# Record scatters that wait for one exponential each, and routing ahead of the shared expert, in an attention and mixture-of-experts kernel

## The chip, the cores and the metric

The kernel runs on one core of a Trainium2 chip. The metric is the time of the kernel on the device in microseconds (us), smaller is better. Traces show the engines of the core by short names: PE is TensorE (matrix products), PEld its weight loads, DVE is VectorE, ACT is ScalarE, POOL is GpSimd, SP is SyncE, which here only issues DMAs.

## The reference

The input is 8 batches of 512 tokens with 128 features. Each batch goes through attention of 16 heads of 8 features, a layer norm, a mixture of 64 experts (8 for each token, 128 places for each expert) with a shared expert beside it, and a second layer norm.

```python
def attention(x):                              # x: (8, 512, 128)
    xh = x.reshape(B, T, 16, 8)
    xc = xh - jnp.mean(xh, axis=1, keepdims=True)
    corr = softmax(jnp.einsum('bthd,bThd->bhtT', xc, xc), axis=-1)
    return jnp.einsum('bhtT,bThd->bthd', corr, xh).reshape(B, T, D)

def route(x):                                  # 8 groups of 8 experts, the best 4 groups stay
    scores = sigmoid(x @ gate_weight.T)
    sfc = scores + e_bias
    group_scores = top_k(sfc.reshape(T, 8, 8), 2)[0].sum(-1)
    topk_idx = top_k(where(in_best_4_groups, sfc, 0.0), 8)[1]
    topk_w = scores[topk_idx]; return topk_idx, 2.5 * topk_w / topk_w.sum()

def moe(x):                                    # an expert takes its first 128 tokens, the rest is dropped
    ye = (silu(xe @ w1.T) * (xe @ w3.T)) @ w2.T      # xe: (64, 128, 128), the tokens by expert
    shared = silu(x @ shared_gate.T) * (x @ shared_up.T) @ shared_down.T
    return segment_sum(weights * ye, token) + shared

x = layernorm(x + attention(x))
x = layernorm(x + moe(x))
```

## The kernel before, in words

**Attention.** The program has no loop: `iterations` writes out eight batches one behind the other. A batch is 16 slots, and each slot has two exponentials, so a batch has 32 (`CHUNKS`), numbered n = 0 to 31 here. For each, `score` (line 651) has TensorE make a block of 128 x 1024 scores in one of two halves of the PSUM tile S and raise the semaphore `scored`. ScalarE waits for it, takes the exponential into E, which is the upper half of the tile `large` (line 891), and raises `exp_done`. TensorE may write a half of S again once the exponential before last is done, so the two engines hand the halves back and forth. Between two scores, `weigh` (line 665) multiplies E with the values into PV; after each quarter of the heads ScalarE copies PV to OT (`copy_quad`, line 876), TensorE turns it (`turn_quad`, line 675), and VectorE divides it into O (`leave`, lines 1037 and 1040).

**What rides along.** While batch b is attended, batch b+1 is prepared (`prep_...`: the transposes `lr0` to `lr7`, line 569, which VectorE or ScalarE copies into LR, lines 1157 and 869) and batch b-1 is finished (`post_...`): its layer norm x1, its transpose `xt` (line 583), the router's product `logits` (line 598), the shared expert's products `gate`, `up` and `down` (lines 592, 604 and 611), the places of tokens within experts `pos` (lines 621 and 623) and `totals`. These jobs of TensorE share two PSUM banks M. The tables `SLOT_OF` and `BANK` say in which slot and bank each job stands. A job waits until the bank's last user has read it, and as every engine works in program order, the scores behind a waiting job wait too. ScalarE's share of the work is placed by `EXP_SLOT` and the like, VectorE's by the order of calls in its `batch`. At its end stand `post_scores` to `post_pos`, which end with `index` (line 1300), the rows of the record table that each token is written to.

**The scatters.** When `index` of a batch is ready, GpSimd writes the batch's records (the normed token, the weights and the token's number, 193 floats) to the table `records` in DRAM: `scatter` (line 495) issues 32 indirect DMAs of 128 rows. A scatter waits only for the one three before it to land. From the last scatter on, SP loads the records of four experts at a time, TensorE runs the experts, and GpSimd adds their rows into `sums` (line 513).

**The head of a batch.** TensorE and VectorE read a flag there and branch around a slow path (`row_maxima`) that these inputs do not take.

Of the kernel before, what the change touches and what calls it, by code (L numbers as in the profile page):

```python
# [14 lines left out]
BATCHES, TOKENS, DIM = 8, 512, 128  # L15
# [30 lines left out]
QUADS = HEADS // QUAD  # L46
UNITS = 2 * QUADS
SLOTS_PER_BATCH = 2 * UNITS
CHUNKS = 2 * HEADS


BANK = {"mean0": 1, "mean1": 1, **{f"mean{q}": 0 for q in range(2, BATCHES)}, "lr0": 0, "lr1": 1, "xt": 0, "gate": 1, "logits": 0, "up": 0, "lr2": 1, "down": 0, "lr3": 1,
        "most": 1, "pos": 0, "lr4": 1, "totals": 0, "lr5": 1, "lr6": 0, "lr7": 1}
SLOT_OF = {"mean1": 0, "lr0": 3, "lr1": 4, **{f"mean{q}": q + 2 for q in range(2, BATCHES)}, "xt": 5, "logits": 6, "gate": 6, "up": 7, "lr2": 9, "down": 9, "lr3": 11,
           "most": 12, "pos": 12, "lr4": 13, "totals": 13, "lr5": 14, "lr6": 15, "lr7": 15}


NORM_SLOT, X1T_SLOT, EXP_SLOT, SIGMOID_SLOT = 3, 5, 6, 7

ACT_TAKES = {3: 11, 6: 15}  # L60

AHEAD = 3

COPY_SLOT = {0: 7, 1: 10, 2: 14, 3: 2}
TURN_SLOT = {0: 8, 1: 10, 2: 14, 3: 2}
PREP_JOBS = [name for name in SLOT_OF if name == "most" or name.startswith("lr")]
FIRST_JOBS = [name for name in SLOT_OF if name in PREP_JOBS or name.startswith("mean")]
MID_JOBS = [name for name in SLOT_OF if not name.startswith("mean")]
POST_JOBS = ["xt", "logits", "gate", "up", "down", "pos", "totals"]
WEIGHT_JOBS = EXPERTS // 4 + EXPERTS // 8  # L70
PHASES = {"prologue": ["mean0", "most"], "first": FIRST_JOBS, "mid": MID_JOBS, "last": POST_JOBS, "epilogue": POST_JOBS}
RUNS = {"prologue": 1, "first": 1, "mid": BATCHES - 2, "last": 1, "epilogue": 1}
# [2 lines left out]
              "square", "norms", "largest", "spread", "slow", "neg_small", "shift"]  # L75
POST_STEPS = (["y"] + [f"stats{i}" for i in range(4)] + [f"moments{i}" for i in range(4)]
              + ["veps", "r2", "vr2", "corr", "rstd", "number"] + [f"x1_{i}" for i in range(4)]
              + ["g1", "s1", "scores", "sfc", "hi4", "lo4", "hi2", "t2", "u2", "lo2", "hi1", "t1", "u1",
                 "lo1", "gs", "ge", "gt", "geL", "beats", "rank", "keep", "tmp", "tmp0"]
              + [f"top{i}" for i in range(4)] + [f"rest{i}" for i in range(4)]  # L80
              + ["mask", "maskb", "wsel", "wsum", "wsum2", "wrec", "recw",
# [6 lines left out]
def post_norm_block(nc, x, gate_w, e_bias, w1, w2, w3, s_gate, s_up, s_down, out):  # L88
    with ExitStack() as ctx:
# [70 lines left out]
        scores = sb("scores", [P, TILES * EXPERTS])  # L160
# [205 lines left out]
        def record_of(p):  # L366

            return recs[p % 2], indices[p % 2]

        def scatters_before(p, way):  # L370

            return 16 * len(range(way, TILES * TOP, AHEAD)) * (p // 2)
# [79 lines left out]
        def _(pool):  # L452
# [33 lines left out]
            def scatter(p):  # L486

                rec, index = record_of(p)
                wait(pool, post, post_at(p, "index"))
                for i in range(TILES):  # L490
                    for k in range(TOP):
                        n = i * TOP + k
                        landed = scattered[p % 2][n % AHEAD]
                        wait(pool, landed, scatters_before(p, n % AHEAD) + 16 * (n // AHEAD))
                        pool.indirect_dma_start(  # L495
                            records, bass.IndirectOffsetOnAxis(ap=index[:, i * TOP + k:i * TOP + k + 1], axis=0),
                            rec[:, i, :], None, bounds_check=last_slot, oob_is_err=False).then_inc(landed, 16)
# [331 lines left out]
        def _(act):  # L829
# [41 lines left out]
            def copy_quad(b, g):  # L871

                wait_next(act, unit_weighed, UNITS * b + 2 * g + 2)
                if not isinstance(b, int) or b > 0 or g > 0:
                    wait_next(act, quad_turned, QUADS * b + g)
                nc.scalar.copy(OT[:, :], PV[g % 2][:, :]).then_inc(quad_copied, 1)  # L876

            def batch(phase, b):

                wait(act, exp_done, b * CHUNKS)  # L880
                wait(act, prep, prep_at(b, "shift"))
                nc.scalar.copy(shift_now[:, :], shift[:, bass.ds(b, 1)]).then_inc(shift_taken, 1)
                wait(act, shift_taken, b + 1)
                for slot in range(SLOTS_PER_BATCH):
                    u = slot // 2
                    for i in range(2 * (slot % 2), 2 * (slot % 2) + 2):
                        n = QUAD * u + i
                        if i == 0 and (u >= 2 or not isinstance(b, int) or b > 0):
                            wait(act, unit_weighed, b * UNITS + u - 1)
                        wait_next(act, scored, b * CHUNKS + n + 1)  # L890
                        nc.scalar.activation(E[:, u % 2, 2 * (i // 2):2 * (i // 2) + 2, i % 2, :],  # L891
                                             S[:, 2 * (n % 2):2 * (n % 2) + 2, :], ACT.Exp,
                                             bias=shift_now[:, :]).then_inc(exp_done, 1)
                        if i % 2 == 0:
# [3 lines left out]
                            if slot == COPY_SLOT[QUADS - 1] and phase != "first":  # L898
                                copy_quad(b - 1, QUADS - 1)
# [12 lines left out]
                    if phase != "first":  # L912
                        if slot == EXP_SLOT:
                            exp_logits(phase, b, b - 1)
                            exp_gate(phase, b, b - 1)
# [16 lines left out]
            copy_quad(BATCHES - 1, QUADS - 1)  # L932
            norm_start(BATCHES - 1)
            copy_x1T("epilogue", BATCHES)
            exp_gate("epilogue", BATCHES, BATCHES - 1)
            exp_logits("epilogue", BATCHES, BATCHES - 1)
            gate_sigmoid(BATCHES - 1)


# [69 lines left out]
        def _(dve):  # L1009
# [172 lines left out]
            def post_shared_h(phase, b, p, t):  # L1182
                wait(dve, act_post, act_post_at(p, "gate_sigmoid"))
                bank, n = job(phase, b, "gate")
                v.tensor_tensor(sg[:, :], M[bank][:, :], eg[:, :], ALU.mult).then_inc(read[bank], 1)
                wait(dve, read[bank], n + 1)
# [121 lines left out]
            def batch(phase, b):  # L1308
# [33 lines left out]
                if with_post:  # L1342
                    post_top(p, t)
                    post_shared_out(phase, b, p)
                    post_record(p, t)
                leave(b, 1)
                if with_prep:
                    take_most(phase, b, q)
                if with_post:
                    post_pos(phase, b, p, t)  # L1350
                if with_prep:
                    take_turned(phase, b, 4)
                if with_post:
                    post_totals(phase, b, p)
                if with_prep:
# [46 lines left out]
            wait(dve, pv_read, QUADS * BATCHES)  # L1402
            post_norm(p, t)
            post_x1(p, t)
            post_shared("epilogue", BATCHES, p, t)
            post_scores("epilogue", BATCHES, p, t)
            post_shared_h("epilogue", BATCHES, p, t)
            post_groups(p, t)
            post_top(p, t)
            post_shared_out("epilogue", BATCHES, p)  # L1410
            post_record(p, t)
            post_pos("epilogue", BATCHES, p, t)
            post_totals("epilogue", BATCHES, p)
            v.memset(w2bd, 0.0).then_inc(w2_cleared, 1)  # L1414
            dve.wait_ge(w2_cleared, 1)
# [101 lines left out]
```

## Time and profile before

| what | value |
|---|---|
| time, median of 3 runs | 839.75 us (836.62 to 840.13) |
| the profiled execution, its own time | 837.62 us |
| its span, first to last instruction | 835.7 us |
| mean clock granted to TensorE | 0.729 of full speed |
| attention, first to last exponential | 20.05 to 575.0 us |
| GpSimd's record scatters, first and last issue | 103.10 and 662.18 us |
| the experts and the sums, up to the last store | from 663 to 835.7 us |

Busy time counts an engine from the start to the end of its instructions. In a timeline the bracket behind a row says how long the engine had been idle and whose signal ended that; "remote" stands for a signal that the trace can't tie to an instruction that had just ended, and "issue" for idle time that ended by nothing the trace shows.

### The profile page before, as it was taken

The page shows a single profiled execution, that of the slowest core. Times are in us where ns is not written, and L with a number is a line of the kernel's source. Part 1 is how long each engine was busy: PE and PEld are TensorE (multiplying, and loading weights), DVE is VectorE, ACT ScalarE, POOL GpSimd, SP SyncE. Part 2 cuts the span into 40 slices and gives each one's busy share as a digit, 9 for nine tenths or more (in the row PEclk, how much of TensorE's full clock was granted, in tenths as well). Part 3 has the DMA queues.
Part 4 walks back from the last instruction along what each step waited for, and adds up shares of the span by engine and source line. Part 5 has one row for each costly group of instructions (what it writes and reads, how often), then busy time and mean ns, then how long its engine had stood idle before and what let it go on. Part 6 is the DMA issues. An engine that isn't in the chain of part 4 may idle for free.

```text
span 835.7 us, 8680 instructions
## 1 busy us (share of the span) xinstructions
PE 451.0 (54%) x2948; PEld 202.0 (24%) x2948; DVE 346.2 (41%) x1133; ACT 385.6 (46%) x515; POOL 372.1 (45%) x401
## 2 busy tenths in 40 slices
PE   4998941772396149526921992295315266665400
PEld 4332310220132013102300230021213155554300
DVE  5425830561176037404820570155444134434336
ACT  2889951771395149516920882295101132222107
POOL 2000077037305710670176027504737528888856
PEclk9899995895598569756965895598556557667655
DMA  3999510000000000000000000000000135654378
GB/s 101 221 260 224 140 61 16 1 19 9 5 1 20 4 0 14 5 4 1 15 4 1 1 15 3 1 1 15 2 14 1 44 96 93 94 77 52 35 180 241
DMA packets 83123, 43.64 MB, mean 52 GB/s; under 512 B 13319, under 2 KB 82707, under 8 KB 83072
## 3 DMA queue, kind: packets, MB, share of 16 engines
q1 hardware_dynamic: 61568, 36.18, 17.3%
q0 software_dynamic: 21504, 6.81, 7.2%
q8 instruction: 29, 0.48, 0.2%
q14 instruction: 22, 0.18, 0.1%
HBM read 21.27 MB, written 44.40 MB: 79 GB/s over the span
## 4 chain that ended last, share of the span: by engine, by line
PE 29%; another core or an unknown queue 23%; ACT 20%; issue 12%; DVE 11%; POOL 3%; DMA 1%; SPq 0%; ACTq 0%; DVEq 0%; POOLq 0%
ACT large L891 13%; PE PV L665 8%; PE S L651 6%; POOL sums L513 3%; PE S L788 3%; PE M L803 3%; PE M L569 2%; ACT OT L876 2%; PE PV L675 2%; PE M L770 1%; PE M L557 1%; ACT LR L869 1%; DVE large L1414 1%; PE PV L797 1%
## 5 line engine op out<-in xcount | busy, mean ns | idle before, releaser
L495 POOL DMA_INDIRECT records<-rec,index x256 | 250.7, 979 | 406.7 <-DVE index L1300 330.5
L891 ACT ACTIVATE large<-S,shift_now 128x1024 f32<-128x1024 f32 x256 | 277.3, 1121 | 225.6 <-remote 175.6
L651 PE MATMUL S<-LR 64*128 64x512 bf16 x512 | 108.9, 425 | 195.8 <-ACT large L891 110.1
L665 PE MATMUL PV<-large,V 128*9 128x512 f32 x1024 | 151.2, 666 | 0.7 <-DVE O L1040 0.4
L513 POOL DMA_INDIRECT sums<-centred,target x64 | 99.2, 1551 | 40.1 <-DVE centred L1467 23.3
L651 PEld LDWEIGHTS S<-LR 64*128 64x128 bf16 x512 | 25.0, 94 | 353.9 <-ACT large L891 203.9
L1037 DVE RECIPROCAL rden<-PV 128x16 f32<-128x16 f32 x32 | 8.1, 254 | 192.4 <-PE PV L675 107.3
L1157 DVE COPY LR<-M 128x1024 bf16<-128x1024 bf16 x42 | 28.8, 687 | 66.1 <-remote 47.6
L964 ACT ACTIVATE X<-S 128x256 f32<-128x256 f32 x16 | 6.1, 384 | 75.2 <-PE S L788 75.2
L675 PE MATMUL PV<-ident,OT 128*128 128x128 f32 x128 | 23.3, 309 | 24.1 <-ACT OT L876 18.2
L803 PE MATMUL M<-large,AK 128*128 128x256 f32 x64 | 26.1, 548 | 9.6 <-DVE AK L1447 9.6
L943 ACT COPY large<-M 128x512 f32<-128x512 f32 x8 | 4.7, 586 | 55.4 <-PE M L770 35.1
L788 PEld LDWEIGHTS S<-large,AK 128*128 128x128 f32 x128 | 28.1, 306 | 3.0 <-ACT AK L956 1.1
L788 PE MATMUL S<-large,AK 128*128 128x128 f32 x128 | 28.4, 397 | 0.7 <-ACT AK L956 0.7
L797 PE MATMUL PV<-ident,AK 128*128 128x128 f32 x32 | 8.2, 345 | 32.9 <-DVE AK L1440 32.9
L665 PEld LDWEIGHTS PV<-large,V 128*9 128x9 f32 x1024 | 15.4, 89 | 36.4 <-issue 33.1
L675 PEld LDWEIGHTS PV<-ident,OT 128*128 128x128 f32 x128 | 14.9, 152 | 34.6 <-ACT OT L876 26.1
L569 PE MATMUL M<-ident_b,AK 128*128 128x128 bf16 x224 | 23.1, 228 | 0.0
L569 PE MATMUL M<-ident_b,AQ 128*128 128x128 bf16 x224 | 22.9, 227 | 0.0
L770 PE MATMUL M<-ident,large 128*128 128x128 f32 x64 | 13.4, 363 | 12.8 <-DVE large L1420 8.8
L876 ACT COPY OT<-PV 128x512 f32<-128x512 f32 x32 | 19.0, 593 | 1.2 <-issue 1.2
L1180 DVE TENSOR_SCALAR sg<-eg 128x512 f32<-128x512 f32 x8 | 3.5, 434 | 37.1 <-ACT eg L852 29.3
(183 smaller groups left out, 685.2 us busy)
## 6 DMA issues: line engine op xcount, KB each, us to landing
records<-blank SPq DMA_DIRECT2D x1, 6176.0 KB, 33.0
X<-records SPq DMA_DIRECT2D x16, 386.0 KB
large<-sums SPq DMA_DIRECT2D x24, 256.0 KB, 4.2
sums<-blank SPq DMA_DIRECT2D x2, 2112.0 KB, 28.8
large<-L_ffn_w_dram SPq DMA_DIRECT2D x2, 2048.0 KB, 18.1
records<-rec,index POOLq DMA_INDIRECT x256
X<-L_attn_x_dram SPq DMA_DIRECT2D x8, 256.0 KB, 2.8
sums<-Z SPq DMA_DIRECT2D x8, 256.0 KB, 2.2
```

Source lines behind the costliest of these rows:

```text
L495: pool.indirect_dma_start(records, bass.IndirectOffsetOnAxis(ap=index[:, i * TOP + k:i * TOP + k + 1], axis=0), rec[:, i, :], None, bounds ...
L513: pool.indirect_dma_start(sums[n % SUMS], bass.IndirectOffsetOnAxis(ap=target[:, u, i:i + 1], axis=0), ye[:, u, i, :], None, bounds_check= ...
L569: mm = pe.transpose(bank[:, side * TOKENS + i * P:side * TOKENS + (i + 1) * P], A[:, i, 2 * j:2 * j + 2, :].rearrange("p a c -> p (a c)"), ...
L651: mm = pe.matmul(S[:, 2 * (n % 2) + j, :], LR[rows, pair, 0, tile * P:(tile + 1) * P], LR[rows, pair, 1, :], start=True, stop=True)
L665: mm = pe.matmul(PV[g % 2][32 * i:32 * i + VCOLS, :], V[:, 2 * c + k, QUAD * g + i, :], E[:, u % 2, i, k, :], start=c == 0 and k == 0, sto ...
L675: mm = pe.transpose(PV[g % 2][:, i * P:(i + 1) * P], OT[:, i * P:(i + 1) * P], ident[:, :])
L770: mm = pe.transpose(M[bank][:, i * P:(i + 1) * P], src, ident[:, :])
L788: mm = pe.matmul(S[:, 2 + u % 2, i * P:(i + 1) * P], xeT[:, u % 2, i * CAP:(i + 1) * CAP], w13_flat[:, bass.ds((GROUP_OF * s + i) * P, P)] ...
L803: mm = pe.matmul(M[u % 2][:, 2 * r * DIM:(2 * r + 2) * DIM], ehT[:, u % 2, r * CAP:(r + 1) * CAP], w2bd_flat[:, bass.ds((2 * s + r) * 2 * ...
L876: nc.scalar.copy(OT[:, :], PV[g % 2][:, :]).then_inc(quad_copied, 1)
L891: nc.scalar.activation(E[:, u % 2, 2 * (i // 2):2 * (i // 2) + 2, i % 2, :], S[:, 2 * (n % 2):2 * (n % 2) + 2, :], ACT.Exp, bias=shift_now ...
L1157: v.tensor_copy(LR[:, j, :, :].rearrange("p a t -> p (a t)"), Mb[bank]).then_inc(read[bank], 1)
```

## The change

A scatter now also waits for the exponentials: scatter number n of batch p waits until exponential 22 + n, counted from the start of batch p+1, is done (`exps_for`). A batch's 32 scatters so run from the 22nd exponential of the batch in which it is routed to the 21st of the one after. The count stops at the last exponential of the program, so of batch 6 only the first ten scatters wait one by one, and batch 7's wait for none. Beside that the routing is moved ahead of the shared expert: `xt` and `logits` stand one slot earlier, `pos` at slot 10 in place of 12, `up` and `down` behind it, in the order of all engines.

```diff
-BANK = {"mean0": 1, "mean1": 1, **{...}, "lr0": 0, "lr1": 1, "xt": 0, "gate": 1, "logits": 0, "up": 0, "lr2": 1, "down": 0, "lr3": 1,
-        "most": 1, "pos": 0, "lr4": 1, "totals": 0, "lr5": 1, "lr6": 0, "lr7": 1}
-SLOT_OF = {"mean1": 0, "lr0": 3, "lr1": 4, **{f"mean{q}": q + 2 ...}, "xt": 5, "logits": 6, "gate": 6, "up": 7, "lr2": 9, "down": 9, "lr3": 11,
-           "most": 12, "pos": 12, "lr4": 13, "totals": 13, "lr5": 14, "lr6": 15, "lr7": 15}
-NORM_SLOT, X1T_SLOT, EXP_SLOT, SIGMOID_SLOT = 3, 5, 6, 7
-ACT_TAKES = {3: 11, 6: 15}
+BANK = {"mean0": 1, "mean1": 1, **{...}, "lr0": 0, "lr1": 1, "xt": 0, "logits": 0, "gate": 1, "lr2": 0, "lr3": 0, "pos": 0,
+        "up": 1, "most": 1, "down": 0, "totals": 1, "lr4": 0, "lr5": 1, "lr6": 0, "lr7": 1}
+SLOT_OF = {"mean1": 0, "lr0": 3, "lr1": 4, "xt": 4, **{f"mean{q}": q + 1 ...}, "logits": 5, "gate": 6, "lr2": 8, "lr3": 9, "pos": 10,
+           "up": 11, "most": 12, "down": 13, "totals": 13, "lr4": 14, "lr5": 14, "lr6": 15, "lr7": 15}
+NORM_SLOT, X1T_SLOT, LOGITS_SLOT, GATE_SLOT, SIGMOID_SLOT = 3, 4, 5, 6, 7
+ACT_TAKES = {3: 9, 6: 15}
 AHEAD = 3
+FIRST_AT = 22
-COPY_SLOT = {0: 7, 1: 10, 2: 14, 3: 2}
+COPY_SLOT = {0: 7, 1: 10, 2: 14, 3: 1}
...
+        def exps_for(p, n):
+            return min((p + 1) * CHUNKS + FIRST_AT + n, BATCHES * CHUNKS)
...
                         n = i * TOP + k
+                        if exps_for(p, n) > exps_for(p, n - 1):
+                            wait(pool, exp_done, exps_for(p, n))
                         landed = scattered[p % 2][n % AHEAD]
                         wait(pool, landed, scatters_before(p, n % AHEAD) + 16 * (n // AHEAD))
...
                 if with_post:
+                    post_scores(phase, b, p, t)
                     post_shared(phase, b, p, t)
-                    post_scores(phase, b, p, t)
-                    post_shared_h(phase, b, p, t)
+                    post_groups(p, t)
                 leave(b, 0)
-                if with_post:
-                    post_groups(p, t)
                 if with_prep:
                     take_turned(phase, b, 2)
                 if with_post:
                     post_top(p, t)
-                    post_shared_out(phase, b, p)
+                    post_shared_gate(phase, b, p)
                     post_record(p, t)
+                    post_pos(phase, b, p, t)
+                    post_shared_up(phase, b, p)
                 leave(b, 1)
                 if with_prep:
                     take_most(phase, b, q)
                 if with_post:
-                    post_pos(phase, b, p, t)
+                    post_shared_out(phase, b, p)
+                    post_totals(phase, b, p)
                 if with_prep:
                     take_turned(phase, b, 4)
-                if with_post:
-                    post_totals(phase, b, p)
```

`post_shared_gate` and `post_shared_up` are the two halves of the old `post_shared_h`. After the last batch the same order holds.

**GpSimd, the first scatters of a batch's records** (here those of the second record buffer; `scattered1_0` to `scattered1_2` are the landings). Before:

```order
L495 DMA records<-rec1,index1 8192x193 [waits post]
L495 DMA records<-rec1,index1 8192x193 x2
L495 DMA records<-rec1,index1 8192x193 [waits scattered1_0]
L495 DMA records<-rec1,index1 8192x193 [waits scattered1_1]
L495 DMA records<-rec1,index1 8192x193 [waits scattered1_2]
```

And now:

```order
L503 DMA records<-rec1,index1 8192x193 [waits exp_done,post]
L503 DMA records<-rec1,index1 8192x193 [waits exp_done] x2
L503 DMA records<-rec1,index1 8192x193 [waits scattered1_0,exp_done]
L503 DMA records<-rec1,index1 8192x193 [waits scattered1_1,exp_done]
L503 DMA records<-rec1,index1 8192x193 [waits scattered1_2,exp_done]
```

Every one of the 32 has its own wait on `exp_done`; nothing else on GpSimd's queue moved.

**VectorE, from the experts chosen (`mask_b`) to the places (`pos`)**, in a batch in the middle. `Z` is the shared expert's last sum, `rden` and `O` divide a quarter of the heads, `rec` gets the weights. Before:

```order
L1258 CAST mask_b<-mask 128x256 [waits post]
L1263 TENSOR_TENSOR Z<-M,rec 128x512 [waits written0]
L1270 TENSOR_TENSOR wsel<-mask,scores 128x256
L1272 TENSOR_REDUCE wsum<-wsel 128x4 [waits post]
L1274 TENSOR_SCALAR wsum<-wsum 128x4 [waits post]
L1276 RECIPROCAL wsum<-wsum 128x4 [waits post]
L1279 TENSOR_TENSOR rec<-scores,wsum 128x4x64 [waits post]
L1037 RECIPROCAL rden<-PV 128x16 [waits pv_read,quad_turned]
L1040 TENSOR_TENSOR O<-PV,rden 128x4x32 [waits pv_recip]
L1125 TENSOR_REDUCE largest_all<-M 128x1 [waits written1]
L1287 TENSOR_TENSOR pos<-M,count 128x256 [waits written0]
```

And now:

```order
L1270 CAST mask_b<-mask 128x256 [waits post]
L1194 TENSOR_TENSOR sg<-M,eg 128x512 [waits act_post]
L1282 TENSOR_TENSOR wsel<-mask,scores 128x256
L1284 TENSOR_REDUCE wsum<-wsel 128x4 [waits post]
L1286 TENSOR_SCALAR wsum<-wsum 128x4 [waits post]
L1288 RECIPROCAL wsum<-wsum 128x4 [waits post]
L1291 TENSOR_TENSOR rec<-scores,wsum 128x4x64 [waits post]
L1299 TENSOR_TENSOR pos<-M,count 128x256 [waits written0]
```

`Z`, the quarter's division and `largest_all` moved behind `index`; the shared expert's product with the gate (`sg`) stands in front of `wsel` now, where it came ahead of the routing before.

## Rows read from the trace of the kernel before

**Rows 1.** The page's first line and its busy time of each engine over the span.

```profile
span 835.7 us, 8680 instructions
PE 451.0 (54%) x2948; PEld 202.0 (24%) x2948; DVE 346.2 (41%) x1133; ACT 385.6 (46%) x515; POOL 372.1 (45%) x401
```

**Rows 2.** Busy time by stretch, one batch each, from first exponential to first exponential.

```profile
core 0: us, PE busy (x) PEld busy (x) DVE busy (x) ACT busy (x) POOL busy (x), PEclk, DMA share, GB/s
64.30:108.30 44.00, 39.43 (x322) 14.07 (x314) 31.18 (x106) 40.51 (x48) 4.19 (x4) 1.00 0.79 169
108.30:187.85 79.55, 42.41 (x314) 14.64 (x312) 32.81 (x108) 41.17 (x48) 35.46 (x36) 0.81 0.07 22
...
504.17:575.00 70.83, 39.16 (x242) 10.20 (x242) 22.13 (x83) 39.02 (x45) 27.26 (x28) 0.73 0.03 6
```

**Rows 3.** Waits over the whole span: who waited for whom, us, times, longest.

```profile
POOL records L495 <- DVE index L1300: 330.5, 8, 97.3
...
ACT large L891 <- remote: 175.6, 25, 19.2
```

**Rows 4.** ScalarE's timeline: end of the third batch and head of the fourth.

```profile
180.86 1.12 ACT L891 ACTIVATE large<-S,shift_now 128x1024 f32<-128x1024 f32 x1 [0.18 <-PE S L651]
...
187.85 1.11 ACT L891 ACTIVATE large<-S,shift_now 128x1024 f32<-128x1024 f32 x1 [3.25 <-remote]
197.72 1.11 ACT L891 ACTIVATE large<-S,shift_now 128x1024 f32<-128x1024 f32 x1 [8.76 <-remote]
...
218.06 1.11 ACT L891 ACTIVATE large<-S,shift_now 128x1024 f32<-128x1024 f32 x1 [16.41 <-remote]
221.90 1.12 ACT L891 ACTIVATE large<-S,shift_now 128x1024 f32<-128x1024 f32 x1 [2.72 <-remote]
...
225.24 1.11 ACT L891 ACTIVATE large<-S,shift_now 128x1024 f32<-128x1024 f32 x1 [0.55 <-PE S L651]
```

**Rows 5.** TensorE's timeline of the same stretch: two of its scores.

```profile
183.33 0.39 PE L651 MATMUL S<-LR 64*128 64x512 bf16 x2
...
198.89 0.61 PE L651 MATMUL S<-LR 64*128 64x512 bf16 x2 [7.44 <-issue]
```

**Rows 6.** GpSimd's timeline: the batch's first scatter, one in the middle, the last.

```profile
177.74 0.97 POOL L495 DMA_INDIRECT records<-rec,index  x1 [32.99 <-DVE index L1300]
...
190.59 1.07 POOL L495 DMA_INDIRECT records<-rec,index  x1 [0.30 <-issue]
...
217.56 0.98 POOL L495 DMA_INDIRECT records<-rec,index  x1 [0.30 <-issue]
```

**Rows 7.** VectorE's timeline of the second batch: scores, choice of experts, places.

```profile
83.28 0.29 DVE L1195 TENSOR_SCALAR scores<-el 128x256 f32<-128x256 f32 x1
...
96.49 0.29 DVE L1258 CAST mask_b<-mask 128x256 bf16<-128x256 f32 x1
96.70 0.68 DVE L1263 TENSOR_TENSOR Z<-M,rec 128x512 f32<-128x512 f32 x1
...
102.00 0.18 DVE L1300 TENSOR_SCALAR index<-best 128x32 uint32<-128x32 f32 x1
```

**Rows 8.** ScalarE's timeline of the second batch: exponentials n = 21 and 22.

```profile
92.73 2.30 ACT L891 ACTIVATE large<-S,shift_now 128x1024 f32<-128x1024 f32 x2
```

**Rows 9.** GpSimd's timeline: first scatter of batches 6 and 7, and two row-adds later.

```profile
571.52 0.97 POOL L495 DMA_INDIRECT records<-rec,index  x1 [35.44 <-DVE index L1300]
...
622.49 0.97 POOL L495 DMA_INDIRECT records<-rec,index  x1 [10.19 <-DVE index L1300]
...
662.18 0.97 POOL L495 DMA_INDIRECT records<-rec,index  x1 [0.30 <-issue]
...
695.24 1.55 POOL L513 DMA_INDIRECT sums<-centred,target  x1 [0.30 <-issue]
697.09 1.55 POOL L513 DMA_INDIRECT sums<-centred,target  x1 [0.30 <-DMA sums<-centred,target]
```

**Rows 10.** Waits from 684 to 802 us, the stage of the row-adds: the longest one.

```profile
ACT X L964 <- PE S L788: 73.1, 15, 5.6
```

More of the change, by code:

```diff
@@ L49 @@
 CHUNKS = 2 * HEADS
-BANK = {"mean0": 1, "mean1": 1, **{f"mean{q}": 0 for q in range(2, BATCHES)}, "lr0": 0, "lr1": 1, "xt": 0, "gate": 1, "logits": 0, "up": 0, "lr2": 1, "down": 0, "lr3": 1,
-        "most": 1, "pos": 0, "lr4": 1, "totals": 0, "lr5": 1, "lr6": 0, "lr7": 1}
-SLOT_OF = {"mean1": 0, "lr0": 3, "lr1": 4, **{f"mean{q}": q + 2 for q in range(2, BATCHES)}, "xt": 5, "logits": 6, "gate": 6, "up": 7, "lr2": 9, "down": 9, "lr3": 11,
-           "most": 12, "pos": 12, "lr4": 13, "totals": 13, "lr5": 14, "lr6": 15, "lr7": 15}
-NORM_SLOT, X1T_SLOT, EXP_SLOT, SIGMOID_SLOT = 3, 5, 6, 7
-ACT_TAKES = {3: 11, 6: 15}
+BANK = {"mean0": 1, "mean1": 1, **{f"mean{q}": 0 for q in range(2, BATCHES)}, "lr0": 0, "lr1": 1, "xt": 0, "logits": 0, "gate": 1, "lr2": 0, "lr3": 0, "pos": 0,
+        "up": 1, "most": 1, "down": 0, "totals": 1, "lr4": 0, "lr5": 1, "lr6": 0, "lr7": 1}
+SLOT_OF = {"mean1": 0, "lr0": 3, "lr1": 4, "xt": 4, **{f"mean{q}": q + 1 for q in range(2, BATCHES)}, "logits": 5, "gate": 6, "lr2": 8, "lr3": 9, "pos": 10,
+           "up": 11, "most": 12, "down": 13, "totals": 13, "lr4": 14, "lr5": 14, "lr6": 15, "lr7": 15}
+NORM_SLOT, X1T_SLOT, LOGITS_SLOT, GATE_SLOT, SIGMOID_SLOT = 3, 4, 5, 6, 7
+ACT_TAKES = {3: 9, 6: 15}
 AHEAD = 3
-COPY_SLOT = {0: 7, 1: 10, 2: 14, 3: 2}
+FIRST_AT = 22
+COPY_SLOT = {0: 7, 1: 10, 2: 14, 3: 1}
 TURN_SLOT = {0: 8, 1: 10, 2: 14, 3: 2}
@@ L68 @@
 MID_JOBS = [name for name in SLOT_OF if not name.startswith("mean")]
-POST_JOBS = ["xt", "logits", "gate", "up", "down", "pos", "totals"]
+POST_JOBS = ["xt", "logits", "gate", "pos", "up", "down", "totals"]
 WEIGHT_JOBS = EXPERTS // 4 + EXPERTS // 8
@@ L77 @@
               + ["veps", "r2", "vr2", "corr", "rstd", "number"] + [f"x1_{i}" for i in range(4)]
-              + ["g1", "s1", "scores", "sfc", "hi4", "lo4", "hi2", "t2", "u2", "lo2", "hi1", "t1", "u1",
+              + ["s1", "scores", "g1", "sfc", "hi4", "lo4", "hi2", "t2", "u2", "lo2", "hi1", "t1", "u1",
                  "lo1", "gs", "ge", "gt", "geL", "beats", "rank", "keep", "tmp", "tmp0"]
@@ L897, in batch @@
                                     copy_quad(b, g)
-                            if slot == COPY_SLOT[QUADS - 1] and phase != "first":
-                                copy_quad(b - 1, QUADS - 1)
+                        elif slot == COPY_SLOT[QUADS - 1] and phase != "first":
+                            copy_quad(b - 1, QUADS - 1)
                     if slot == 0:
@@ L912, in batch @@
                     if phase != "first":
-                        if slot == EXP_SLOT:
+                        if slot == LOGITS_SLOT:
                             exp_logits(phase, b, b - 1)
+                        if slot == GATE_SLOT:
                             exp_gate(phase, b, b - 1)
@@ L934, in _ @@
             copy_x1T("epilogue", BATCHES)
+            exp_logits("epilogue", BATCHES, BATCHES - 1)
             exp_gate("epilogue", BATCHES, BATCHES - 1)
-            exp_logits("epilogue", BATCHES, BATCHES - 1)
             gate_sigmoid(BATCHES - 1)
@@ L1180, in post_shared, with post_shared_gate @@
                 t.step("g1", v.tensor_scalar(sg[:, :], eg[:, :], LARGEST_LOG, 1.0, ALU.min, ALU.add))
-            def post_shared_h(phase, b, p, t):
+            def post_shared_gate(phase, b, p):
                 wait(dve, act_post, act_post_at(p, "gate_sigmoid"))
@@ L1185, in post_shared_h, with post_shared_up @@
                 v.tensor_tensor(sg[:, :], M[bank][:, :], eg[:, :], ALU.mult).then_inc(read[bank], 1)
+            def post_shared_up(phase, b, p):
+                bank, n = job(phase, b, "gate")
                 wait(dve, read[bank], n + 1)
@@ L1404, in _ @@
             post_x1(p, t)
+            post_scores("epilogue", BATCHES, p, t)
             post_shared("epilogue", BATCHES, p, t)
-            post_scores("epilogue", BATCHES, p, t)
-            post_shared_h("epilogue", BATCHES, p, t)
             post_groups(p, t)
             post_top(p, t)
-            post_shared_out("epilogue", BATCHES, p)
             post_record(p, t)
             post_pos("epilogue", BATCHES, p, t)
+            post_shared_gate("epilogue", BATCHES, p)
+            post_shared_up("epilogue", BATCHES, p)
+            post_shared_out("epilogue", BATCHES, p)
             post_totals("epilogue", BATCHES, p)
```

1 line of the change is left out of this document (removed).

## The prediction

> **What bounds the kernel now.** I read the busy time of each engine first [rows 1]. Over the span of 835.7 us none is busy for much more than half of it: TensorE 451.0 us, ScalarE 385.6. An average over stages hides the limit, so the next view is the busy time by batch [rows 2]. The second batch of the attention, 64.30 to 108.30, takes 44.00 us, and ScalarE is busy for 40.51 of them: there ScalarE sets the pace, 44.0 / 32 = 1.375 us per exponential. The next batch takes 79.55 us with the same work (ScalarE 41.17). The six batches from 108.30 to 575.00 take 466.7 us, 77.8 each. The two rows differ in GpSimd: 4 scatters in the fast batch, 36 in the slow one. So some 34 us per batch, six times, are idle time.
>
> Whose signal ends that idle time stands in the waits: the exponentials waited 175.6 us, 25 times, for "remote" [rows 3]. ScalarE's timeline shows where [rows 4]. At the head of the fourth batch the exponentials start at 187.85, 197.72, 218.06 and 221.90, and from 225.24 on the waits are short again. In TensorE's timeline the scores that the exponential at 197.72 needs start at 183.33 and are busy for 0.39 us [rows 5]; those for 218.06 start at 198.89. So TensorE had done its work 14 and 18 us earlier, and its signal came late. GpSimd's timeline has the cause beside it: the batch's 32 scatters run from 177.74 to 217.56, 31 steps of 1.28 us (0.98 busy and 0.30 between) [rows 6]. The exponential at 180.86 is still on time, the next ones are late, until 4.3 us after the last scatter (217.56 to 221.90). Hence my reading: while scatters come at 1.28 us without a break, TensorE's signals are held, and what is held grows. All eight trains start as soon as VectorE has `index` [rows 3]: nothing slows them.
>
> Two rows say how strong the effect is at other rates. The first three scatters hold nothing: the exponential at 180.86 waited 0.18 us in the ordinary way [rows 4]. And the row-adds of the last stage, also indirect DMAs of 128 rows, come each 1.85 us (695.24 to 697.09) [rows 9]; in that stage the longest wait is ScalarE's for TensorE, 73.1 us in 15 times, put down to an instruction, not to "remote" [rows 10]. So a pace of 1.85 us does no harm, 1.28 does, and the change lies between.
>
> **The change, part by part.** The sum is made against the profiled execution, 837.6 us (835.7 of span and 1.9 around it), 2.1 below the median of 839.75.
>
> *The wait for one exponential.* A scatter costs GpSimd nothing more; behind it on its queue stand only further scatters, and who waits for those (the record buffer, two batches on) has a batch to spare. What the wait does is to close a loop: when TensorE's signal is late, the exponential is, then the scatter is, and the pause lets the signals through. In a batch without held signals it hardly binds, as an exponential takes 1.375 us and a scatter 1.28.
>
> *When the train starts.* In the second batch the old order has scores at 83.28, the chosen experts at 96.49, `index` at 102.00 [rows 7]. The scores come a slot earlier, 2 x 1.375 = 2.8 us; `hT`, `Z` and a quarter's division leave the stretch, which I count as three pieces of `Z`'s 0.68 us [rows 7], 2.0 us. `index`, ready at 102.2, then is at about 97.4. The 22nd exponential is the first of the two at 92.73 and ends at 93.8 [rows 8]. So the train starts 3.6 us behind its marks. A scatter wins back 1.375 - 1.28 = 0.1 us, about 3 us over 32, so the marks start to bind only once held signals have cost these 3.6 us; after that the pause is there whenever it is needed.
>
> *A batch.* Below, 44.0 us, when nothing is held. Above, 32 x 1.85 + 3.6 = 62.8 us, the pace that the row-adds show to be harmless. I take 44.0 + 3.6 + 0.4 = 48.0, 1.5 us per exponential, nearer to the lower end, since the loop should need only a little more than the 1.28 at which the signals jam; the 0.4 is my estimate of TensorE waiting at slot 4 for x1 and at slots 9 and 12 for a bank, beside a ScalarE that has 44.00 - 40.51 = 3.5 us to spare in a batch. Six batches: 6 x (77.8 - 48.0) = 178.8 us less. The second batch gets scatters beside its last eight exponentials: 2 us more.
>
> *After the last batch.* From the last exponential (575.00) to the first scatter of batch 7 (622.49) 47.5 us pass [rows 9]. Now 22 scatters of batch 6 are left there, unpaced, 28.2 us, while the routing crosses from TensorE to the others as often as before, less twice for `up` and `down`. Either the 28.2 us bound it (19 less) or signals are held as long as the longest shown, 19.2 us [rows 3] (19 more). I take nothing between. The shared expert, the clearing and the weights' transposes follow `index` some 8 us later and lie beside batch 7's 32 scatters (622.49 to 662.18). `Z`'s DMAs on SP's queue go later by the same and are needed only by the row-adds. What follows 662.18 stays.
>
> Sum: 837.6 - 178.8 + 2 = 660.8, say **661 us**. With the bounds: 837.6 - 202.8 - 19 = 616 and 837.6 - 90.0 + 2 + 19 = 769.
>
> **The rivals.**
>
> *The loop settles slower.* A pace of 1.85 us per exponential gives batches of 62.8 us and 837.6 - 90.0 + 2 = 750 us. For it: signals were already late in the third batch, whose train was no faster. Against: its scatters ran unpaced. Chance 0.20 for 700 to 800.
>
> *Slower than before: signals pass only once no scatter is on its way.* Then the loop makes it worse. The last train needed 4.3 us after its last scatter [rows 4, 6]. With two halves of S two exponentials can run, each lets a scatter go, and the next signal comes 4.3 us later: 2 x 1.11 + 4.3 = 6.5 us for two, 104 us for a batch, 837.6 + 6 x 26.5 + 2 = 999 us. It decides from 77.8 / 32 = 2.43 us per exponential on. Against it: three scatters under way held nothing at 180.86, and the row-adds overlap too. Chance 0.10, milder forms included.
>
> *VectorE shuts GpSimd out.* Scatters move beside VectorE's work, which is 31.18 us of a batch [rows 2]. If GpSimd could not scatter in that time, 31.2 + 32 x 1.28 = 72.2 us would bound a batch: 837.6 - 6 x 5.6 + 2 = 806 us. Against: the scatter at 190.59, beside VectorE's copies, took 1.07 us, not 0.98 [rows 6]. The Trainium skill, "SBUF — State Buffer", section "Who interferes with whom", states that VectorE's two-port modes and GpSimd exclude each other for a whole instruction. By that rule this rival would hold wherever copies stand; the row agrees in direction, with a tenth. Chance 0.04.
>
> *Scatters are not the cause, the branch at a batch's head is.* The stalls sit there, and the change removes no branch: 838 us. Against: the second batch has the same branch and takes 44.00 us [rows 2]. The Trainium skill, "Runtime: NRT & Kernel Launch", section "Instruction fetch mechanics", states that a taken branch out of the fetched window stalls for the target's code. By that rule the time would stay; the trace shows such a branch without a stall. Chance 0.04.
>
> **How the numbers follow.** Forecast (616 to 700) 0.62, the slower loop 0.20, VectorE 0.04, branch 0.04, worse 0.10. The range 616 to 769 holds the first and most of the second, 0.8. A measurement of this kernel tells about 0.5% from no change. Faster by more: 0.62 + 0.20 + 0.04 + 0.01 of the branch's case = 0.87; within: 0.03; slower: 0.10.
>
> **What would show it.** Right: batches of 45 to 52 us from the third on; "remote" ahead of exponentials falls from 175.6 to under 30 us; scatters wait for ScalarE's exponential in most places and their mean distance is 1.4 to 1.6 us; TensorE's granted clock in those batches rises from 0.73 [rows 2]; `index` comes within 35 us of a batch's head; 40 to 55 us lie between the last exponential and batch 7's first scatter. Wrong: batches over 63 us, or long "remote" waits while scatters come at marks; then pauses of the loop's size don't free the signals. If "remote" is gone and batches are long all the same, the moved jobs cost more than 0.4 us.

## The result and the profile after

The changed kernel takes **699.93 us** (median of 10 runs), the kernel before 840.46 beside it: a ratio of **0.8315** (0.8285 to 0.8344), faster by a sixth. The forecast was 661, with 616 to 769 as its range. The direction and the mechanism came as argued; the size is 39 us short, at the far end of the forecast's own band (616 to 700). Disturbed runs are left out of the ratios; the profiles of two experiments (64 rows, 128x1 memset) come from such runs, and of these two profiles only the distances between scatters are read.

The profiled execution took 697.1 us, with a span of 695.0. Busy time by stage: the second batch, the six batches after it, the stretch from the last exponential to batch 7's first scatter, batch 7's train, and the rest. The columns are those of [rows 2].

```profile
68.53:118.55 50.02, 41.57 (x318) 14.47 (x314) 32.84 (x108) 40.94 (x49) 10.80 (x11) 0.97 0.66 140
118.55:447.24 328.69, 249.03 (x1802) 87.89 (x1802) 184.99 (x610) 243.24 (x285) 189.28 (x192) 0.91 0.05 11
447.24:478.88 31.64, 8.60 (x36) 4.32 (x36) 18.64 (x73) 3.92 (x8) 21.83 (x22) 0.50 0.02 2
478.88:519.18 40.30, 19.37 (x82) 13.61 (x82) 14.25 (x13) 4.18 (x8) 30.25 (x31) 0.58 0.05 8
519.18:695.00 175.82, 83.21 (x316) 66.40 (x316) 74.05 (x264) 49.23 (x121) 117.31 (x121) 0.61 0.56 108
```

Six batches take 328.7 us where they took 466.7: 54.8 each for 77.8, where a batch without held signals took 44.0 [rows 2]. The granted clock in them is 0.91. So most of the idle time is gone, but nearly 11 us per batch are left. The waits of the changed kernel say what they are.

```profile
POOL records L503 <- DVE index L1312: 123.5, 8, 95.9
POOL records L503 <- ACT large L899: 78.4, 75, 3.3
ACT large L899 <- PE S L659: 50.4, 44, 3.3
ACT large L899 <- remote: 39.2, 14, 4.6
```

The scatters now wait for an exponential, 75 times. The exponentials' "remote" waits fell from 175.6 us to 39.2, the longest from 19.2 to 4.6 [rows 3]. They did not vanish. ScalarE's timeline at the end of the fifth batch, then TensorE's and GpSimd's at the same place:

```profile
265.02 7.43 ACT L899 ACTIVATE large<-S,shift_now 128x1024 f32<-128x1024 f32 x7 [2.07 <-PE S L659]
276.71 1.11 ACT L899 ACTIVATE large<-S,shift_now 128x1024 f32<-128x1024 f32 x1 [4.25 <-remote]
278.85 1.11 ACT L899 ACTIVATE large<-S,shift_now 128x1024 f32<-128x1024 f32 x1 [0.55 <-remote]
```

```profile
272.43 0.39 PE L659 MATMUL S<-LR 64*128 64x512 bf16 x2
273.73 0.39 PE L659 MATMUL S<-LR 64*128 64x512 bf16 x2
278.35 0.85 PE L683 MATMUL PV<-ident,OT 128*128 128x128 f32 x4 [4.23 <-ACT OT L884]
```

```profile
268.00 0.97 POOL L503 DMA_INDIRECT records<-rec,index  x1 [4.01 <-DVE index L1312]
269.28 0.98 POOL L503 DMA_INDIRECT records<-rec,index  x1 [0.30 <-ACT large L899]
...
275.68 0.98 POOL L503 DMA_INDIRECT records<-rec,index  x1 [0.30 <-issue]
278.09 0.97 POOL L503 DMA_INDIRECT records<-rec,index  x1 [1.44 <-issue]
280.24 0.97 POOL L503 DMA_INDIRECT records<-rec,index  x1 [1.17 <-ACT large L899]
```

The same fault shows here in small. The scores that start at 272.43 are done at 272.82, those of 273.73 at 274.12; their exponentials start at 276.71 and 278.85, and TensorE then idles 4.23 us, waiting in turn for ScalarE. From 268.00 to 275.68 seven scatters had come at 1.28 us without a pause. The train starts only when `index` is there (268.00, 37.6 us after the batch's head at 230.44). Its first mark, the 22nd exponential, is the first of the seven from 265.02 on and ends at 266.1, so the train is 1.9 us behind its marks. The seven exponentials from 265.02 on take 7.43 us, 1.06 each, so that the marks pass faster than scatters can go at 1.28, and nothing paces the train until exponentials are already late. The forecast had the train 3.6 us behind; 1.9 were enough. TensorE's granted clock falls as well: after the 4.23 us in which it idled it is 0.50, the lower of its two levels, from 278.8 to 282.0, and 1.00 again from 282.2 on. There are three such places in most batches: the 8th to 10th exponential, the 22nd, and the 29th to 32nd.

### The profile page after: what moved, and what is told of

The parts are those of the page before. It is cut to its first block, busy times and chain, and to the rows that moved or that the text cites. A ratio compares the mean times of both kernels' runs of the same rounds, so it can differ in the third digit from the quotient of the medians.

```text
span 695.0 us, 8873 instructions
## 1 busy us (share of the span) xinstructions
PE 451.7 (65%) x2948; PEld 212.1 (31%) x2948; DVE 351.2 (51%) x1133; ACT 385.2 (55%) x515; POOL 374.4 (54%) x401
## 4 chain that ended last, share of the span: by engine, by line
PE 38%; ACT 23%; DVE 18%; issue 9%; another core or an unknown queue 8%; DMA 2%; POOL 1%; SPq 0%; ACTq 0%; DVEq 0%
ACT large L899 16%; PE PV L673 9%; PE S L659 8%; PE M L811 4%; PE S L796 4%; PE PV L683 2%; PE M L577 2%; ACT OT L884 2%; PE M L606 2%; PE M L778 1%; PE M L565 1%; POOL sums L521 1%; PE M L612 1%; PE PV L805 1%
## 5 line engine op out<-in xcount | busy, mean ns | idle before, releaser
L899 ACT ACTIVATE large<-S,shift_now 128x1024 f32<-128x1024 f32 x256 | 276.5, 1120 | 99.7 <-PE S L659 50.4
L673 PE MATMUL PV<-large,V 128*9 128x512 f32 x1024 | 146.5, 641 | 4.2 <-ACT large L899 2.4
L659 PE MATMUL S<-LR 64*128 64x512 bf16 x512 | 104.1, 405 | 46.9 <-ACT large L899 38.2
L811 PE MATMUL M<-large,AK 128*128 128x256 f32 x64 | 28.7, 595 | 9.5 <-DVE AK L1458 9.5
L952 ACT COPY large<-M 128x512 f32<-128x512 f32 x8 | 4.7, 586 | 50.6 <-issue 25.3
L796 PEld LDWEIGHTS S<-large,AK 128*128 128x128 f32 x128 | 30.2, 326 | 3.5 <-ACT AK L965 1.1
L796 PE MATMUL S<-large,AK 128*128 128x128 f32 x128 | 30.1, 415 | 0.7 <-ACT AK L965 0.7
L811 PEld LDWEIGHTS M<-large,AK 128*128 128x128 f32 x64 | 16.1, 278 | 16.1 <-issue 12.4
L591 PE MATMUL M<-ident,rec 128*128 128x128 f32 x32 | 7.1, 361 | 21.1 <-DVE rec L1183 21.1
## 6 DMA issues: line engine op xcount, KB each, us to landing
large<-L_ffn_w_dram SPq DMA_DIRECT2D x2, 2048.0 KB, 19.2
```

The source lines that it names most:

```text
L659: mm = pe.matmul(S[:, 2 * (n % 2) + j, :], LR[rows, pair, 0, tile * P:(tile + 1) * P], LR[rows, pair, 1, :], start=True, stop=True)
L673: mm = pe.matmul(PV[g % 2][32 * i:32 * i + VCOLS, :], V[:, 2 * c + k, QUAD * g + i, :], E[:, u % 2, i, k, :], start=c == 0 and k == 0, sto ...
L796: mm = pe.matmul(S[:, 2 + u % 2, i * P:(i + 1) * P], xeT[:, u % 2, i * CAP:(i + 1) * CAP], w13_flat[:, bass.ds((GROUP_OF * s + i) * P, P)] ...
L811: mm = pe.matmul(M[u % 2][:, 2 * r * DIM:(2 * r + 2) * DIM], ehT[:, u % 2, r * CAP:(r + 1) * CAP], w2bd_flat[:, bass.ds((2 * s + r) * 2 * ...
```

## The experiments

Ratios are to runs of the kernel before on the same chip; that kernel's medians were 842.22, 825.22, 826.95 and 822.96 us in the four sets of runs, so ratios are compared, not times. "A batch" is the mean of the third to eighth, up to the end of the last exponential.

**The order alone.**

```
-                        if exps_for(p, n) > exps_for(p, n - 1):
-                            wait(pool, exp_done, exps_for(p, n))
```

> The changed kernel without the scatter's wait: the new order of the routing alone. If the wait makes the gain (held signals), scatters run at 1.28 us again, the batches from the third on take 74 to 80 us, and the time is 805 to 845 us. If the earlier routing makes it, batches stay near 55 us and the time near 700.

Measured: 871.34 us, ratio 1.0338 (1.0292 to 1.0384), slower than the kernel before. A batch takes 76.1 us, and the second batch, free of scatters for most of its length before, now 82.8 for 44.0. The longest stall grew to 31 us:

```profile
ACT large L897 <- remote: 188.4, 15, 31.2
```

The reordering by itself takes the jam from no batch and brings it into the one that had none.

**The wait alone**, in the old order (`exps_for` is added with it).

```
+FIRST_AT = 22
...
+                        if exps_for(p, n) > exps_for(p, n - 1):
+                            wait(pool, exp_done, exps_for(p, n))
```

> The kernel before with the scatter's wait alone, FIRST_AT 22, the old order of the routing. If the wait makes the gain and the order only feeds it, batches of 55 to 60 us and 705 to 745 us in all, the epilogue's 47 us from the last exponential to the first scatter of batch 7 included. If the wait needs the earlier routing, since a train that starts far behind its marks runs unpaced at 1.28 us, batches of over 70 us and over 800.

Measured: 726.56 us, ratio 0.8618 (0.857 to 0.8666). A batch takes 59.1 us, the stretch from the last exponential to batch 7's first scatter 48.1. The wait makes most of the gain. The order is worth 0.8618 - 0.8315 = 3% on top of it: 4 us per batch and 16.5 us of that last stretch, less 10 us lost in the first two batches.

**Four scatters of 32.** 28 of a batch's 32 record scatters are left out.

```
-                    for k in range(TOP):
+                    for k in range(1):
```

(with the marks 8 exponentials apart and the landing counts to match)

> The changed kernel with 4 of a token tile set's 32 record scatters per batch (the other 28 left out, so most records stay blank), each still waiting for its exponential. It prices the rest of a batch. If held signals make up all that a batch of 54.8 us has over 44, it takes 44 to 46 us, and the time is some 625 us (six times 10 less, and some 12 less at the end). If the moved jobs cost TensorE time of their own, it stays at 50 us or more, 660 and up.

Measured: 604.07 us, ratio 0.7186 (0.7146 to 0.7225). Two batches of it:

```profile
112.58:157.00 44.42, 38.76 (x316) 14.17 (x312) 31.85 (x106) 40.84 (x49) 3.90 (x4) 1.00 0.05 13
157.00:201.41 44.41, 38.70 (x316) 14.17 (x312) 32.13 (x107) 40.83 (x48) 3.90 (x4) 1.00 0.04 12
```

So a batch without held signals takes 0.4 us more than before, and the whole of 54.8 - 44.4 = 10.4 us comes with the scatters. No exponential waits for "remote", and their waits for TensorE's scores are 27.4 us in all, where the changed kernel has 50.4 for the scores and 39.2 for "remote". TensorE's granted clock is 1.00 here and 0.91 in the changed kernel's batches, so some of the 10.4 may be TensorE at its lower level after it was held; how much was not separated. The first batch takes 47.5 us here as in the changed kernel, 44.25 before (20.05 to 64.30), with no scatter beside it: the new order costs 3.2 us there. Which of its moves does was not tried.

**A later mark.**

```
-FIRST_AT = 22
+FIRST_AT = 26
```

> FIRST_AT 26 for 22: the first mark is later than index, so a train never starts behind its marks. If the holds come from stretches of catching up at 1.28 us, batches fall to 48 to 51 us and the time to 665 to 680. If they come from the pace of one scatter per exponential itself, or from bunches of exponentials after a hold, batches stay at 54 to 56 us and the time within 1% of the changed kernel, four more scatters at the end (5 us) included.

Measured: 704.17 us, ratio 0.834 (0.8292 to 0.8387), no different from the changed kernel; a batch takes 55.5 us. Starting on the mark does not help: the trains of batches 0 to 5 start on their marks, 3.6 to 5.5 us after `index`, and still have four to six steps of 1.28 us in a row. That fits exponentials which were held and then come in a bunch, each letting a scatter go; it was not traced one by one.

**Sixteen scatters of 32.** Half the scatters are left out, a mark every second exponential.

```
-                    for k in range(TOP):
+                    for k in range(4):
```

> The changed kernel with 16 of each batch's 32 record scatters (4 of a token's 8 experts; the rest left out), each waiting for two exponentials more. If a scatter per 2.75 us holds nothing, batches take 44.4 us as with 4 scatters, and the time is 604 plus some 20 us for the scatters after the last batch, 610 to 630. If the hold goes with the number of scatters, batches are near 49.6 (the middle of 44.4 and 54.8) and the time 645 to 660.

Measured: 612.94 us, ratio 0.7432 (0.7383 to 0.7482); a batch takes 44.8 us, though three scatters at a train's start still come at 1.28. At 2.55 us on the mean no exponential waits for "remote", and the hold does not go with the number of scatters.

**Half the rows of each scatter.** The upper 64 partitions' records are left out.

```
-                            records, bass.IndirectOffsetOnAxis(ap=index[:, i * TOP + k:i * TOP + k + 1], axis=0),
-                            rec[:, i, :], None, bounds_check=last_slot, oob_is_err=False).then_inc(landed, 16)
+                            records, bass.IndirectOffsetOnAxis(ap=index[0:64, i * TOP + k:i * TOP + k + 1], axis=0),
+                            rec[0:64, i, :], None, bounds_check=last_slot, oob_is_err=False).then_inc(landed, 16)
```

> The changed kernel with all 32 scatters of a batch, each of 64 rows instead of 128 (the upper 64 partitions' records left out). If the rows of a scatter (its descriptors) hold the signals, batches are 44.4 to 48 us, as with half the scatters, and the time 605 to 650. If each scatter instruction does, whatever its rows, batches stay at 52 to 56 us and the time at 670 to 700.

Measured: 704.99 us in a single run, beside 825.22 for the kernel before, a ratio of 0.854 for 0.8315: no gain, rather a loss, with half the rows. A scatter of 64 rows still costs GpSimd 1.21 us from one to the next. So fewer rows do not lessen the hold; but as the scatters also come 0.07 us closer, this run does not show that rows have no part in it.

**A memset between scatters**, which keeps them apart.

```
                         if exps_for(p, n) > exps_for(p, n - 1):
+                            nc.gpsimd.memset(spare[:, :], 0.0).then_inc(spaced, 1)
+                            wait(pool, spaced, p * TILES * TOP + n + 1)
                             wait(pool, exp_done, exps_for(p, n))
```

(`spare` is a tile of 128x256)

> The changed kernel with a memset of 128x256 on GpSimd and a wait for it ahead of each paced scatter, so that paced scatters never come closer than about 1.6 to 1.7 us. If the short runs at 1.28 us are what holds signals, held time nearly goes, a batch is bound by 32 times that distance, 51 to 53 us, and the time is 675 to 690. If the mean pace sets the hold, batches stay at 54 to 58 us, and the time is 697 to 725.

Measured: 677.86 us, ratio 0.8208 (0.8154 to 0.8261), faster than the changed kernel by more than the intervals. GpSimd's timeline, and three batches by the windows:

```profile
213.50 0.97 POOL L507 DMA_INDIRECT records<-rec,index  x1 [0.28 <-POOL spare L502]
214.47 0.33 POOL L502 MEMSET spare<- 128x256 f32 x1
215.08 0.97 POOL L507 DMA_INDIRECT records<-rec,index  x1 [0.28 <-POOL spare L502]
```

```profile
116.72:161.13 44.41, 38.64 (x320) 14.17 (x312) 33.44 (x106) 40.81 (x48) 36.63 (x56) 1.00 0.11 31
161.13:205.54 44.41, 38.82 (x320) 14.17 (x312) 33.53 (x107) 40.81 (x48) 36.91 (x55) 1.00 0.06 14
298.35:353.53 55.18, 42.73 (x316) 15.45 (x312) 32.55 (x105) 41.02 (x49) 45.74 (x69) 0.88 0.04 8
```

At 1.58 us apart (213.50 to 215.08) a full set of 32 scatters lies beside batches of 44.41 us, as long as those with 4 scatters. All "remote" waits of the exponentials are gone. GpSimd falls behind, though: 32 x 1.6 = 51 us of scatters for 44.4 of batch. By the seventh batch (55.18) it is late enough to bound the batch; the distance experiment below names that wait. Behind the last exponential the scatters are not kept apart here, as they wait for no further one.

**More TensorE instructions.**

```
+                for k in range(4):
+                    pe.matmul(S[:, 2 * (n % 2), 0:1], LR[0:HEAD_ROWS, pair, 0, tile * P:(tile + 1) * P],
+                              LR[0:HEAD_ROWS, pair, 1, 0:1], start=True, stop=True)
```

> The changed kernel with 4 more matmuls of one column ahead of each exponential's scores, into columns that the scores then overwrite: some 8 more TensorE instructions (weight loads counted) beside 27 per exponential, about 0.1 to 0.3 us of its time. If the hold goes with the number of TensorE instructions that pass while scatters run, batches grow to 59 to 66 us and the time to 725 to 775. If it goes with the scatters alone, batches grow by no more than the matmuls' own time, to 55 to 60, and the time is 700 to 735. A copy with 4 scatters per batch is to price the matmuls' own time.

Measured: 720.23 us, ratio 0.8733 (0.8675 to 0.8791). A batch takes 56.7 us, 1.9 more; the first batch, which no scatter meets, grew by 3.1 (47.5 to 50.6). So over the six batches the added matmuls cost no more than their own time. But the second batch grew by 6.3 (50.0 to 56.3), so that a small hold from them is not ruled out, and a loop that slows down could hide more of it. The copy with 4 scatters was not run, as the first batch gives the price of the matmuls.

**The distance alone**, in the kernel before: old order, no wait for an exponential.

```
+                        if p < BATCHES - 1:
+                            nc.gpsimd.memset(spare[:, :], 0.0).then_inc(spaced, 1)
+                            wait(pool, spaced, p * TILES * TOP + n + 1)
```

> The kernel before, old order, no wait for an exponential: only a memset of 128x256 and a wait for it ahead of each scatter of the first seven batches, so that they come each 1.58 us in an open loop. If the distance between scatters alone decides (1.28 holds TensorE's signals, 1.58 does not), batches take 44 to 52 us, bound by 32 x 1.6 on GpSimd, and the time is 680 to 715. If it is the wait for an exponential that lets the signals through, batches stay at 76 to 82 us and the time at 825 to 845.

Measured: 677.39 us, ratio **0.82** (0.8163 to 0.8237), a little under the 680 of the first expectation. Two batches by the windows, and VectorE's largest wait from 190 to 400, for the record buffer that an older train still reads:

```profile
106.51:148.99 42.48, 38.58 (x316) 13.97 (x312) 33.58 (x106) 40.45 (x49) 34.98 (x54) 1.00 0.13 40
148.99:191.32 42.33, 38.53 (x316) 13.97 (x312) 33.19 (x106) 40.34 (x48) 35.10 (x53) 1.00 0.06 15
```

```profile
DVE rec L1177 <- DMA records<-rec,index: 29.6, 4, 9.0
```

No exponential waits for "remote" at all. A distance of 1.58 us is enough; neither the exponential's wait nor the order is needed for it. Later batches take up to 54.6 us behind that wait for the buffer.

These batches also tell more of the new order's price. Beside the same memset they take 42.3 to 42.5 us in the old order and 44.41 in the new, so the moved jobs cost 2 us. That the kernel before took 44.0 lies at a batch's head: its first two exponentials start 2.1 us apart there (64.30 and 66.41), here 1.0 (106.51 and 107.53). The reason was not traced.

**A smaller distance.** The memset experiment of above with `spare` of 128x1, and of 128x128.

> The filler's experiment with a memset of 128x1, so that paced scatters are at least some 1.36 us apart instead of 1.58. If the limit lies between 1.28 and 1.36, nothing is held any more, batches take 44.4 to 46 us and the time is 635 to 655. If it lies above 1.36, or if the memset's own time is what lets signals pass, batches are 50 to 55 us and the time 675 to 700.

> The same with a memset of 128x128, scatters at least some 1.45 us apart. If the limit lies below 1.45, batches take 44.4 to 47 us (32 x 1.45 = 46.4), and the time is 640 to 660. If it lies between 1.45 and 1.58, signals are held again, batches are 49 to 54 us and the time 670 to 695.

Measured: with 128x1 (1.37 us apart at the least) ratio 0.8445 (0.8398 to 0.8492); with 128x128 (1.47) 684.22 us, ratio 0.8262 (0.821 to 0.8314), a batch of 50.5 us. In the second the exponentials' waits are 6.5 us for "remote" and 59.8 for TensorE's scores, which were none and 34.2 with 128x256, and its third batch takes 52.88 for 44.41. So a memset as such does not free the signals; the limit, the distance below which they are held, lies between 1.47 and 1.58 us in this kernel. Distance and length of the memset grow together in these runs; that the distance is what counts fits the sixteen scatters at 2.55 us on the mean and the row-adds at 1.85 us [rows 9], which have no memset between them. Two things stay open: with 128x1 the kernel is slower than without any memset (0.8315), which a limit on the distance alone does not explain, and the two larger memsets do not differ in time beyond their intervals, only in their batches.

**The memset on six batches only**, in the kernel before.

```
-                        if p < BATCHES - 1:
+                        if p < BATCHES - 2:
```

> The kernel before, with the memset and its wait ahead of the scatters of batches 0 to 5 only; batch 6's, most of which come after the last exponential, run at 1.28 us again. If GpSimd's queue of scatters bounds the end, the 32 scatters save 0.3 us each: 10 us less than with the filler on seven batches, a ratio to the kernel before of 0.805 to 0.81. If signals held in the routing of the last batch take it back, the ratio is 0.815 to 0.83.

Measured: 687.31 us, ratio 0.8331 (0.8284 to 0.8377): worse than on seven batches, as the second expectation has it and a little beyond. The last scatter is issued 9 us earlier (496.89 against 505.95), but the end comes 12 us later. ScalarE's waits after the attention, of this kernel, then of the one with seven:

```profile
ACT large L948 <- remote: 78.1, 3, 45.6
```

```profile
ACT large L948 <- PE M L775: 31.4, 8, 17.6
```

The weights' transposes at the end are TensorE work too (`M`, L775), and ScalarE copies their results. One of them and its copy, with six batches:

```profile
472.41 1.12 PE L775 MATMUL M<-ident,large 128*128 128x128 f32 x4 [9.91 <-issue]
493.47 0.59 ACT L948 COPY large<-M 128x512 f32<-128x512 f32 x1 [21.11 <-remote]
```

The transposes are done at 473.5 and their copy starts at 493.47: the signal comes 19.9 us late, beside scatters at 1.28 us. (The wait of 45.6 us is mostly for transposes that had not begun; the signal itself was 17.5 us late there, 454.2 to 471.77.) So the transposes end at 522.6 and the first expert's work on TensorE starts at 523.9; with seven batches they end at 468.6, and the experts start at 511.4, when their records have been loaded. The memset on batch 7's train as well was not tried.

## Why the prediction was right, and where its size failed

- **Cause.** Held signals of TensorE were the right reading: the distance, with nothing changed but a memset and its wait ahead of a scatter, gives 0.82. The rate reading held in sharper form than given: not the mean pace counts but the distance from one scatter to the next. With the memset the first trains have a mean of 1.63 us and hold nothing; the changed kernel's have nearly the same mean, with stretches at 1.28.
- **The step that failed: "A batch", 48.0 us** (1.5 us per exponential, "the loop should need only a little more than the 1.28 at which the signals jam"). Measured 54.8, which is 328.7 - 287.9 = 40.8 us for the six, more than the whole 36.1 us by which the span exceeds its forecast of 658.9. Of the term's parts the 44.0 + 0.4 came out to the tenth (44.42 with 4 scatters), in part by luck: beside spaced scatters the old order takes 42.3 to 42.5, so the moved jobs cost some 2 us and a shorter head of the batch gave most of it back. The 3.6 for held signals was the mis-sized one: 10.4. It was sized from evenly spaced exponentials at 1.375 us, and they come in bunches of about 1.0. The limit is above 1.47, and the loop lets scatters run at 1.28 until something is late, then pauses, then runs on. A pause restores the mean and does not spread the scatters.
- **Start of a train.** In the second batch `index` came as worked out: its first scatter 33.2 us after the head (said: 97.4 - 64.3 = 33.1 for `index`). In the later batches the first scatter came 36.3 to 39.4 us after it, and `index` not within 35, as held signals delay the routing too: with 4 scatters the first one came 32.6 us after the head. The mean distance within the trains of batches 0 to 5 is 1.57 to 1.65 us for 1.4 to 1.6; "remote" is 39.2 for under 30.
- **The first two batches.** 8.3 us more than said: the second takes 50.0 for 46, the first 47.5 for 44.25, which I had not charged, and the first starts 1.0 later.
- **After the last batch.** Said 47.5 with 0 or 19 either way; measured 31.6, 15.9 less. Batch 6's last scatter is issued at 474.75, 27.5 us after the last exponential, near the 28.2 of the lower bound; then `index` of batch 7 follows, at 478.4. Taking "nothing between" two far ends cost 16 us here.
- **The rest.** Batch 7's train and what follows take 0.6 and 2.3 us more than before [rows 1, 9]. The terms add up: 8.3 + 40.8 - 15.9 + 0.6 + 2.3 = 36.1 us.
- **The rivals.** The slower loop (62.8 us per batch) has the right mechanism at nearly twice the size (18.8 us over 44.0 for 10.4); the truth lies between it and the forecast. That signals pass only when no scatter is on its way falls: in the memset experiment a scatter is issued every 1.58 us (211.94, 213.50, 215.08), never with 4.3 us between two of them, and batches take 44.41. VectorE shutting GpSimd out falls in the same batches, where a train of 32 runs from 157.65 to 208.44 beside VectorE's 33.5 us per batch. The branch falls too: in the distance experiment it stands at every batch's head and the batches take 42.3 to 42.5 us. The Trainium skill, "Runtime: NRT & Kernel Launch", section "Instruction fetch mechanics", states that a taken branch out of the fetched window stalls for the target's code; no stall of a size that matters here shows at the heads of these batches.

What stays open is what inside the chip holds the signals, and whether the limit moves with TensorE's work.

## What to carry to other kernels

When back-to-back indirect DMAs on GpSimd make another engine's signals late, first put a fixed distance between them; here a five-line memset in the old order (0.82) did better than a table of slots and a wait that closes a loop (0.8315). A wait for progress paces the mean, and after every delay it lets the queue catch up at full speed, which is the speed that does the harm. A rate that two rows bracket (1.28 harms, 1.85 does not) is worth one run that narrows it, before a term of the sum rests on its near end.

## What the hardware showed that was not expected

- The limit is narrow. In this kernel scatters 1.58 us apart leave TensorE's signals on time for whole batches; at 1.47 the exponentials are late again, and at 1.28 in an open loop ScalarE waits up to 31.2 us for one of them.
- Less data does not help: 64 rows instead of 128 shorten the distance from 1.28 to 1.21 us and gain nothing. The Trainium skill, "SBUF — State Buffer", section "Who interferes with whom", states that a DMA never contends with a compute engine. Of the ports no run here speaks against that; but scatters are not free for the other engines, and here the measurement decides: with only a memset and its wait ahead of each scatter, batches of 77.8 us on the mean [rows 2] take 42.3 to 42.5 until the record buffer bounds them.
- After the attention it is the same: with the last two trains at 1.28 us, signals of TensorE come up to 19.9 us late, and an earlier last scatter gives a later end.
